# Decoder of two layers on one core: work moved between engines in the cross attentions, and the first closing sum moved into the position attention

**Profiler page.** The page is one execution under the profiler, slowest core; times in us unless marked ns, Lnnn a source line. Parts: engine busy times, 40 slices in busy tenths (PEclk is TensorE's granted clock), DMA queues, the critical chain, the costliest instruction groups (busy, mean ns, idle before and its releaser), DMA issues. The chain is left out here.

```text
span 1602.1 us, 38832 instructions
## 1 busy us (share of the span) xinstructions
PE 1255.1 (78%) x12952; PEld 876.6 (55%) x13019; DVE 1145.0 (71%) x2584; ACT 916.9 (57%) x2549; POOL 967.6 (60%) x1144
## 2 busy tenths in 40 slices
PE   4799999999999499897787479980437999897590
PEld 2366666666667255554444369970434656564490
DVE  6999989988983377777766646655366888886473
ACT  3578778778787266565554234432325767664243
POOL 3677767767764666587888725553146446566264
PEclk9899999999999799899998689995768999999695
DMA  4344344343110232122110122217232212110333
GB/s 171 120 147 162 144 148 162 144 148 121 71 60 7 73 90 52 45 68 58 45 36 28 41 59 78 75 39 200 72 89 77 62 46 68 53 33 10 109 99 110
DMA packets 172134, 136.94 MB, mean 85 GB/s; under 512 B 62166, under 2 KB 132101, under 8 KB 171939
## 3 DMA queue, kind: packets, MB, share of 16 engines
q1 hardware_dynamic: 165284, 122.51, 24.9%
q0 software_dynamic: 6656, 11.94, 2.3%
HBM read 47.63 MB, written 46.55 MB: 59 GB/s over the span
## 5 line engine op out<-in xcount | busy, mean ns | idle before, releaser
L848 DVE TENSOR_REDUCE cross_negmax<-cross_scores 128x4 f32<-128x512 f32 x256 | 175.2, 686 | 73.7 <-PE cross_scores L487 69.7
L1423 POOL TENSOR_TENSOR own_pn<-own_p,own_recip 128x512 f32<-128x512 f32 x128 | 133.2, 1041 | 133.2 <-DVE own_recip L1474 128.4
L608 ACT ACTIVATE cross_pt<-cross_scoresT 128x512 f32<-128x512 f32 x256 | 152.2, 595 | 72.5 <-PE cross_scoresT L498 71.5
L1431 POOL TENSOR_TENSOR own_qk_sum<-own_straight,own_swapped 128x512 f32<-128x512 f32 x128 | 165.9, 1296 | 43.6 <-DMA own_swapped<-own_crossed 39.8
L1374 ACT ACTIVATE own_p<-own_scores,own_negmax 128x128 f32<-128x128 f32 x512 | 181.8, 374 | 3.7 <-DVE own_negmax L1480 3.2
L497 PE MATMUL cross_scoresT<-cross_identb,cross_less 128*128 128x128 bf16 x1024 | 145.4, 222 | 32.2 <-POOL cross_less L720 25.4
L602 ACT ACTIVATE cross_high<-cross_proj,cross_low_bias,cross_low_rows 128x512 f16<-128x512 f32 x128 | 99.4, 777 | 98.1 <-PE cross_proj L398 96.8
L498 PE MATMUL cross_scoresT<-cross_q,cross_kblock 128*128 128x128 f16 x1024 | 145.0, 222 | 0.0
L720 POOL TENSOR_TENSOR cross_less<-cross_addmask,cross_negmax 128x512 bf16<-128x512 bf16 x128 | 132.8, 1053 | 11.3 <-DVE cross_negmax L848 6.7
L497 PEld LDWEIGHTS cross_scoresT<-cross_identb,cross_less 128*128 128x128 bf16 x1024 | 101.4, 100 | 65.2 <-POOL cross_less L720 40.1
L1810 POOL DMA_INDIRECT results<-mix0x_yo,mix0x_xg x80 | 77.7, 971 | 73.8 <-DVE mix0x_yo L1842 61.3
(11 more groups left out here) (338 smaller groups left out, 4259.4 us busy)
## 6 DMA issues: line engine op xcount, KB each, us to landing
own_swapped<-own_crossed SPq DMA_DIRECT2D x256, 128.0 KB, 2.0
slots<-own_unused SPq DMA_DIRECT2D x76, 260.0 KB, 2.3
cross_kblock<-cross_krows SPq DMA_DIRECT2D x256, 32.0 KB, 1.9
cross_wstage<-in_mix_w SPq DMA_DIRECT2D x32, 256.0 KB, 2.9
mix0x_xg<-slots SPq DMA_DIRECT2D x40, 130.0 KB, 2.4
cross_cin<-in_ctx SPq DMA_DIRECT2D x16, 256.0 KB, 2.8
cross_xin<-after SPq DMA_DIRECT2D x16, 256.0 KB, 3.5
mix0x_got<-results SPq DMA_DIRECT2D x16, 256.0 KB, 4.0
```

The costliest lines, as they stand in the source:

```text
L608: nc.scalar.activation(pt[u % 3][:], stp[u % 2][:], ACT.Exp, scale=scale).then_inc(s_exp, 1)
L848: nc.vector.tensor_reduce(negmax[u % NB][:], scp[u % 2][:].rearrange("p (h t) -> p h t", h=HU), AX.X, ALU.max, negate=True).then_inc(s_max, 1)
L1423: nc.gpsimd.tensor_tensor(pn[i][:], p[i][:], recip[i][:].unsqueeze(2).to_broadcast([P, HU, P]), ALU.mult)\
L1431: nc.gpsimd.tensor_tensor(qk_sum[f % NQS][:], straight[i][:], swapped[i][:], ALU.add).then_inc(s_qk, 1)
```

**Timings so far.**

| | us |
|---|---|
| median of 3 runs | 1604.32 |
| the profiled execution, its own time | 1604.17 |
| its span | 1602.1 |
| busy in the span: PE / DVE / ACT / POOL | 1255.1 / 1145.0 / 916.9 / 967.6 |
| 560 to 900, cross0 (window 680 to 700, 20 us): PE / DVE / ACT / POOL | 18.11 / 16.99 / 13.65 / 15.77 |
| 1300 to 1400, cross1 (100 us): PE / DVE / ACT / POOL | 91.20 / 82.16 / 67.48 / 56.48 |
| 1080 to 1130, first closing sum: PE / DVE / ACT / POOL, sum of its windows | 0 / 20.83 / 13.18 / 15.89 |
| one group of the position attention on DVE, start to start (1157.78 to 1162.46) | 4.68 |
| one row set of a group normalised on ACT (4 instructions) in the closing sum | 1.65 |

**Computes.**

```python
# x, ctx: 32 x 128 x 128 f32; mask: 32 x 128 x 128, all False
x = layernorm(x + self_attention_rope(x))                          # 16 heads of 64
x = layernorm(x + cross_attention(x, ctx, mask))                   # 16 heads of 8
x = layernorm(x + experts_top2(x))    # residual = x; xn = layernorm(x)*gamma+beta; 8 experts, 2 per row;
                                      # returns residual + output, so x counts twice in the sum
x = layernorm(x + attend_over_batch(x))                            # per position, across the 32 sequences
x = layernorm(x + cross_attention(x, ctx, no mask))
x = layernorm(x + experts_top1(x))                                 # 16 experts with a capacity
```

**Modification.** Cross attentions: the mask (raw mask times -1e18) is made on ACT. The output bias enters the output sum as one more matmul (a row of ones by the bias in two halves), and DVE adds x itself (`xin`, now three buffers); POOL's residual goes. The roots are made once for each quad, and for the second normalisation in the same instruction: `rstd` holds both, and ACT makes the second normalised rows from `ysum` and not from the first. DVE's choice of experts is spread over more slots; the weight staging has two buffers in place of three. Expert pass: the identity is loaded first, and PE doesn't wait for the exponents. First closing sum: x is loaded in the position attention's layout during the expert pass; the sum of the two results (POOL), the addition of x twice and the statistics (DVE), the roots (POOL) and the normalisation (ACT) are done in the position attention, group by group. x3 is no longer stored and loaded. The steps of the position attention's loop are issued oldest group first.

```diff
 # cross_attention_pass, pool
-                row = row_at(t, 8)
-                if row is not None:
-                    root(row)
+                n = quad_at(t, 20)
+                if n is not None:
+                    roots(n)
...
-                    if what == "xT" and masked:
-                        mask(n)
-                    if what == "q3":
-                        residual(n)
...
-                if n is not None and normed:
-                    second_root(n)
 # scalar
+            def mask(n):
...
+                nc.scalar.mul(addmask[n % 2][:], rawmask[n % 2][:], -1e18).then_inc(s_mask, 1)
...
+                nc.scalar.activation(xkeep[n % 2][:, b, :], ysum[n % 2][:, b, :], ACT.Identity,
+                                     scale=rstd[n % 2][:, 1, b:b + 1], bias=nmr[n % 2][:, 1, b:b + 1]).then_inc(s_renorm, 1)
 # tensor
-                three(msc[:, P:2 * P], attTh[row % 2][:], attTl[row % 2][:], wh["o"][:], wl["o"][:]).then_inc(s_O, 1)
+                nc.tensor.matmul(msc[:, P:2 * P], onesf[:], obp[:], start=True, stop=False, skip_group_check=True)
+                more(msc[:, P:2 * P], attTh[row % 2][:], attTl[row % 2][:], wh["o"][:], wl["o"][:]).then_inc(s_O, 1)
 # expert_pass, sync
+            if normed:
+                for a in range(4):
+                    sp.dma_start(mix.by_position[32 * a:32 * a + 32].rearrange("b n t d -> b n (t d)"),
+                                 src.rearrange("b (n a t) d -> a b n (t d)", a=4, t=4)[a]).then_inc(s_pos, 16)
+                sp.wait_ge(s_pos, 64)
...
-            for n in range(NQUAD):
+            for n in range(0 if normed else NQUAD):
                 combine(n)
 # position_attention_pass
+        CHUNKS = ((0, 1), (1, 2), (2, 4), (4, 6), (6, 8))
...
+            for c, (lo, hi) in enumerate(CHUNKS):
+                for a in range(4):
+                    eng.dma_start(part[t][32 * a:32 * a + 32, lo:hi].rearrange("b n q d -> b n (q d)"), by_row[t, a, :, lo:hi])\
+                       .then_inc(s_part[t][c], 16)
...
+            load_parts(sp, 0)
...
+            load_parts(act, 1)
...
+            skewed([(4, roots), (0, first_roots), (-1, add_parts)])
...
+            def add_first(n, i):
+                dve.wait_ge(s_pair, n + 1)
+                late(dve, s_x, n, 2)
+                link(nc.vector.scalar_tensor_tensor(out=first[i][:], in0=x[:, n], scalar=2.0, in1=pair[i][:],
+                                                    op0=ALU.mult, op1=ALU.add))
...
-            skewed([(0, peak), (2, add), (3, norm)])
+            skewed([(5, norm), (4, add), (2, peak), (0, add_first)])
```

More of the change, by code:

```diff
@@ L71 @@
     tile_row: object = None
+    by_position: object = None
     @property
@@ L115, in cross_attention_pass @@
     PIECES = 2 * mix.early
-    NST = 3
+    NST = 2
     PIECE_SLOT = lambda n: 7 * n + 5
@@ L147, in cross_attention_pass @@
         less = many("less", NB, [P, HU, P], BF16)
-        xin, cin, xres = (many(a, 2, [P, QUAD, D]) for a in ("xin", "cin", "xres"))
+        xin, cin = many("xin", 3, [P, QUAD, D]), many("cin", 2, [P, QUAD, D])
         xh, xl, ch, cl = (sb(a, [P, QUAD * S], F16) for a in ("xh", "xl", "ch", "cl"))
@@ L159, in cross_attention_pass @@
         attTh, attTl = many("attTh", 2, [P, P], F16), many("attTl", 2, [P, P], F16)
-        ysum, stats = many("ysum", 2, [P, D]), many("stats", 2, [P, 6])
-        mv, rstd = many("mv", 2, [P, QUAD, 2]), many("rstd", 2, [P, QUAD])
-        veps, nmr = sb("veps", [P, 1]), many("nmr", 2, [P, 1])
+        ysum, stats = many("ysum", 2, [P, QUAD, D]), many("stats", 2, [P, 6])
+        NR = 2 if normed else 1
+        mv = many("mv", 2, [P, QUAD, 2])
+        rstd, nmr = many("rstd", 2, [P, NR, QUAD]), many("nmr", 2, [P, NR, QUAD])
+        veps, nmean = sb("veps", [P, NR, QUAD]), sb("nmean", [P, 1, QUAD])
+        obp, obh, onesf = sb("obp", [P, D], F16), sb("obh", [P, D], F16), sb("onesf", [P, P], F16)
         below, ones = sb("below", [P, P], BF16), sb("ones", [P, P], BF16)
@@ L212, in cross_attention_pass @@
         s_lb = sem("low_bias")
-        s_xin, s_cin = [sem(f"x_in{i}") for i in range(2)], [sem(f"ctx_in{i}") for i in range(2)]
+        s_xin, s_cin = [sem(f"x_in{i}") for i in range(3)], [sem(f"ctx_in{i}") for i in range(2)]
         s_min, s_mask, s_less = [sem(f"mask_in{i}") for i in range(2)], sem("mask_ready"), sem("mask_less_max")
@@ L328, in _ @@
             load_weights("o")
-            for to, frm in ((identb[:], k["ident4"][:, 0:P]), (vbias[:], w["vbias"]), (expo[:], k["expo4"]),
+            for to, frm in ((identb[:], k["ident4"][:, 0:P]), (vbias[:], w["vbias"]), (expo[:], k["expo8"]),
                             (obias[:], w["obias"].partition_broadcast(P))):
@@ L336, in _ @@
             load(xin, s_xin, src, 1)
+            load(xin, s_xin, src, 2)
             def store(row):
@@ L362, in _ @@
                             load(rawmask, s_min, mask_src, n + 2)
+                n = quad_at(t, 21)
+                if n is not None and n + 3 < NQUAD:
+                    sp.wait_ge(s_y, 4 * n + 4)
+                    load(xin, s_xin, src, n + 3)
                 if t == -3:
@@ L377, in _ @@
                     sp.dma_start(mix.b1p[32:33, :].rearrange("q (p c) -> q p c", p=P), b1l[:]).then_inc(s_b1p, 16)
-                row = row_at(t, 10)
-                if row is not None and normed:
-                    store(row)
+                for b in range(QUAD):
+                    n = quad_at(t, 24 + b)
+                    if n is not None and normed:
+                        store(4 * n + b)
             if normed:
@@ L396, in three, with more @@
                 nc.tensor.matmul(out, lh, rl, start=True, stop=False, skip_group_check=True)
+                nc.tensor.matmul(out, ll, rh, start=False, stop=False, skip_group_check=True)
+                return nc.tensor.matmul(out, lh, rh, start=False, stop=True, skip_group_check=True)
+            def more(out, lh, ll, rh, rl):
+                nc.tensor.matmul(out, lh, rl, start=False, stop=False, skip_group_check=True)
                 nc.tensor.matmul(out, ll, rh, start=False, stop=False, skip_group_check=True)
@@ L620, in norm @@
             def norm(row):
-                act.wait_ge(s_rstd, 3 * row + 3)
+                n, b = row // 4, row % 4
+                act.wait_ge(s_rstd, n + 1)
                 if normed:
                     wait(act, s_out[row % NXO], 16 * (row // NXO))
-                    wait(act, s_renorm, row // 4)
                     to = xout[row % NXO][:, 0, :]
@@ L627, in norm, with renorm, out_bias @@
                     to = rows[:, 0, row, 0:D]
[L628 to L634, removed]
-                wait(act, s_affine, n - 1)
-                for b in range(QUAD):
-                    ins = nc.scalar.activation(xkeep[n % 2][:, b, :], xout[b % NXO][:, 0, :], ACT.Copy, scale=rstd2[:, b:b + 1])
-                ins.then_inc(s_renorm, 1)
+                nc.scalar.activation(to, ysum[n % 2][:, b, :], ACT.Identity, scale=rstd[n % 2][:, 0, b:b + 1],
+                                     bias=nmr[n % 2][:, 0, b:b + 1]).then_inc(s_ln, 1)
+            def renorm(row):
+                n, b = row // 4, row % 4
+                act.wait_ge(s_rstd, n + 1)
+                wait(act, s_affine, n - 1)
+                nc.scalar.activation(xkeep[n % 2][:, b, :], ysum[n % 2][:, b, :], ACT.Identity,
+                                     scale=rstd[n % 2][:, 1, b:b + 1], bias=nmr[n % 2][:, 1, b:b + 1]).then_inc(s_renorm, 1)
+            def mask(n):
+                act.wait_ge(s_min[n % 2], 16 * (n // 2 + 1))
+                wait(act, s_S, 16 * (n - 1))
+                wait(act, s_less, 16 * (n - 1))
+                nc.scalar.mul(addmask[n % 2][:], rawmask[n % 2][:], -1e18).then_inc(s_mask, 1)
+            def out_bias():
+                act.wait_ge(s_ob, 1)
+                act.wait_ge(s_oz, 2)
+                nc.scalar.copy(obp[0:1, :], obias_v[0:1, :])
+                nc.scalar.copy(obh[32:33, :], obias_v[32:33, :]).then_inc(s_obh, 1)
             def exp_logits(g):
@@ L669, in _ @@
                     attended(row)
-                row = row_at(t, 9)
-                if row is not None:
-                    norm(row)
+                for b in range(QUAD):
+                    n = quad_at(t, 21 + b // 2)
+                    if n is not None:
+                        (renorm if normed else norm)(4 * n + b)
+                    n = quad_at(t, 23 + b)
+                    if n is not None and normed:
+                        norm(4 * n + b)
+                if masked and t in slot_items and slot_items[t][1] == "xT":
+                    mask(slot_items[t][2])
+                if t == -7:
+                    out_bias()
                 if t in pieces_at:
@@ L703, in _ @@
                 nc.gpsimd.memset(v[i][:, :, :, DH:DH + 1], 1.0).then_inc(s_ones, 1)
+            nc.gpsimd.memset(obp[:], 0.0).then_inc(s_oz, 1)
+            nc.gpsimd.memset(onesf[:], 1.0).then_inc(s_oz, 1)
```

(127 more changed lines are left out.)

97 lines of the change are left out of this document (42 added, 55 removed).

**Forecast.** It took loads and a store-reload gap to bound the closing stretch, and POOL's order the masked cross attention. 29 + 24 + 4 + 2 = 59 us took 1604 to 1545 us, between 1516 and 1578 in 8 of 10 cases.

**Effect.** Run time went down by 2.9%.

The kernel after takes 1554.88 us, the median of 4 runs (1554.14 to 1555.57); the kernel before, run beside it, 1602.86 us. The ratio is 0.9711, 95% interval 0.969 to 0.9732: 48 us less. The profiled execution took 1554.72 us, its span is 1552.9 us.

The account below looks back on a forecast made before the run.

Parts of the forecast that it names:

- The stretch from the experts to the second cross attention: First closing sum and position attention: without store, reload and one DVE addition, ends near 1158 instead of 1187.5, 29 us earlier.
- The first addition: Start of the first closing sum on DVE: about 4 us later, at 1090, since many small loads are issued first.
- A group: Each of 8 groups in the position loop: 4.7 us plus 2.0 of the closing sum's 2.7, 6.7 us on DVE.
- fill and drain: Position attention's longer chain through POOL, ACT and PE: about 14 us on top of DVE's 54 us.
- The lockstep that was feared: Position attention: 13 turns at about 10 us, 130 us against 102; cross attentions gain nothing: 1632 us; slower 0.04.
- The masked cross attention: POOL sets the pace; one root per quad, mask and residual off POOL: 24 us gained, about PE's wait.
- The mask on ScalarE, and the residual: Masked cross attention: both leave POOL, and ACT has room for the mask; part of the 24 us.
- The unmasked cross attention: Second cross attention, where POOL was no limit: the same change gains 4 us.
- The identity ahead in the expert passes: Loading the identity earlier gains about 1 us in each of the two expert passes, 2 us.

**Why the prediction was right, and where a term was wrong.**

The forecast was 1545 us and the kernel took 1554.88, 48 us less than before, for two reasons of about equal size. In the masked cross attention GpSimd (POOL in the rows) held the other engines up, and the change took mask, residual and the roots of single sequences out of its order: with that work put back alone, the pass from first to last maximum took 317.1 us in place of 294.1 (319.7 before) and the kernel 1575.39 us. And the first closing sum no longer goes through memory between two passes: with the old expert passes, closing sum and position attention put back alone the kernel took 1578.89 us, 24.0 us more. Against these stands a loss of 7 us in the unmasked cross attention, which goes when the roots are made by sequence there (1548.09 us).

- *The stretch from the experts to the second cross attention, 29 us forecast.* The traces show 28.2 us, the part put back alone 24. The sum was made of the right terms. The first addition was to come 4 us later than before, for many small loads; measured from the last expert product it came 8.4 us later (24.3 against 16.0 us). The loads were held back more by the change of pass: the first load of the results was issued 7.6 us after the last of them had been sent, where the old closing sum, in the same pass as the experts, issued it after 1.3 us. A group was to cost VectorE 6.7 us and costs 6.3; with fill and drain 68 us were forecast from the first addition to the end of the last output, and it is 65.4 us (1065.96 to 1131.35). So two small misses partly cancel. Put together, the first addition comes 8.4 us later, the idle gap of 21.6 us between the two passes is gone, and one loop of 65.4 us stands in place of the closing sum's 34.7 us and the position attention's 45.7 us. The lockstep that was feared, 13 turns of about 10 us, didn't come.
- *The masked cross attention, 24 us forecast, from the wait of TensorE for the mask less maximum.* It gained 25.6 us over its units and 3.3 us behind them. GpSimd as the cause was right; that the size came out is in part luck. The forecast took nearly all of TensorE's wait (28.7 us from 560 to 860, 37.8 us in the whole pass) as what would go, and 21.3 us of it are still there. It also gave the gain mainly to the wait for each sequence's root. With such a wait put back for each sequence and no work, 59 us of new waits, the pass took only 7.2 us more, for the wait for the next maximum, GpSimd's proper input, fell from 45.9 to 12.1 us at the same time; with mask and residual put back, 20 us of work, it took 13.1 us more. Work has no one rate either: the single roots put back on top of mask and residual, 27 us of work with their waits, cost 9.9 us.
- *The mask on ScalarE, and the residual.* ScalarE had room: the mask takes 616 ns there (4.3 us in 7) where GpSimd needed 1.50 us, and no other engine waits for it in the trace. The residual went into a sum that VectorE makes anyway, which took 0.28 us before and after. For two inputs of 128x512 GpSimd took 1.28 us in the residual, VectorE 0.69 us for an addition of that size in the old closing sum. The Trainium skill, "GPSIMD Engine Reference", section "Engine selection", advises VectorE for such additions, as GpSimd is about two times slower with two inputs; these rows agree, with a ratio of 1.9.
- *The unmasked cross attention, 4 us gain forecast: wrong, and the largest miss.* It lost 6.8 us over its units and 0.8 us behind them. The step that failed was to count only what sharing the roots takes from GpSimd, which was no limit there, and not when its result comes. The rows of a quad (four sequences) are transposed three slots after the shared root; before, three of the four normalisations had long been done by then and only the last was fresh. Now all four wait for one root and come together just ahead of the transposes, for which TensorE waited 5.6 us and its weight loads 8.3 us. With roots and normalisations by sequence put back in this pass alone, it took 249.7 us, exactly as before, and the kernel 1548.09 us.
- *The identity ahead in the expert passes, 2 us forecast.* From the last rows' transposes to the first expert product the traces show 31.0 and 31.9 us in the first pass, 21.5 and 21.5 us in the second: nothing. What failed is the wait: TensorE's first transpose no longer waits for the exponents, but the rows to be transposed land as late (first pass, before and after):

```profile
930.17 0.69 PE L1688 MATMUL mix0x_pT<-mix0x_ident,mix0x_xg 128*128 128x128 f32 x2 [21.45 <-DMA mix0x_expo<-in_c_expo]
```
```profile
901.52 0.66 PE L1709 MATMUL mix0x_pT<-mix0x_ident,mix0x_xg 128*128 128x128 f32 x2 [22.42 <-DMA mix0x_xg<-slots]
```

Together 28 and 29 us of gain, less 8 us of loss, are 49 us of span where 59 were forecast. The unmasked pass came out 12 us under its forecast and the identity 2, the masked pass with what stands behind it 5 over, the closing stretch 1 under.

Open are four things. By the medians the three parts put back singly make 38 of the 48 us (24.0 and 20.5 less 6.8); the traces show the rest as 4 us in the closing stretch, up to 3 behind the masked pass and 3 in it, but no run gives it to a cause. In the closing stretch the way through memory, the addition saved on VectorE and the new order of the steps were not separated, nor in the masked pass the mask and the residual, nor in the unmasked pass the late root and the four normalisations in a row. And it is open how much of the masked pass is TensorE's clock. The granted clock (1.00 is the upper of its two levels, 0.50 the lower) had a mean over the pass of 0.98 after, 0.97 with the waits put back, 0.94 with mask and residual and 0.94 with all of GpSimd's work, and 0.95 before. With mask and residual on GpSimd TensorE was busy 7.5 us longer than after (264.88 against 257.42), though fewer products are recorded, so part of the 13.1 us stands in TensorE's own busy time. Whether the lower clock only follows from the waits wasn't shown.

**What to carry to other kernels.**

The total of an engine's waits in a trace overstates what taking them out is worth, for much of such a wait only moves to the next instruction: here 59 us of waits cost 7.2 us. Work taken from an engine that works in order and that others wait for was worth more, but not at one rate: 20 us of one kind cost 13.1 us, 27 us of another 9.9 us. Batching small operations saves their fixed cost, but makes the first result as late as the last; look at who reads them and when, and batch where the batching engine holds the others up. Where one pass stores what the next loads in another layout, look first at the gap between them: here VectorE idled 21.6 us in it, and the arithmetic had only to be moved.

**What was not expected of the hardware.**

GpSimd's power is not priced by the instruction alone: it took 634 ns for 128x1 and 1.04 us for 128x4 in the kernel before, 728 ns for 128x2 with all of GpSimd's work back in the masked pass, and 1672 ns for 128x8 in the kernel after. The eight powers of a quad in one instruction cost 1.67 us where four of one column and one of four took 3.6 us (4 times 634 and 1045 ns), so sharing halves the cost and doesn't cut it to an eighth. And 59 us of added waits on an engine that was busy two thirds of the pass (194.93 of 301.3 us) cost 7.2 us.
